# Sorting and keeping a row group's neighbour lists in one go, ahead of the next group's first words

## What was changed

The order of VectorE's work is changed, with the places that depend on it. At the end of a group all eight one-hot matrices are made in one go (before: three there, and five after the next group's first `extract`), and the first half of the ranks and the sorted lists are kept right there (before: at the next group's tiles 0 and 1). In the groups with four or six early openings, these come one tile later, and the store of an early sum follows, at the latest in the next group's first tile. In stage "a" the last group's sorting and the steps behind it get earlier places on TensorE and VectorE.

```diff
-            EARLY_TILES = {0: (), 2: (1, 4), 4: (0, 1, 3, 4), 6: (0, 1, 2, 3, 4, 5)}
+            EARLY_TILES = {0: (), 2: (1, 4), 4: (1, 2, 4, 5), 6: (1, 2, 3, 4, 5, 6)}
...
-                multiply_units(pe, "a", [(0.6, place_max, BEFORE, 1), (1.2, place_max, BEFORE, 2), (2, count, LAST), (4, spread_ranks, LAST, 0),
-                                         (4, sort_lists, LAST), (4.6, spread_ranks, LAST, 1), (4.8, place_max, BEFORE, 3)]
-                               + [(place, place_max, BEFORE, 4 + n) for n, place in enumerate((5.6, 6.4, 7.4, 8.2))]
-                               + [(place, place_max, LAST, s) for s, place in enumerate((10, 12, 13.8, 15.4, 17, 18.4, 19.4, 20.4))], second_banks_free)
+                multiply_units(pe, "a", [(0.6, place_max, BEFORE, 1), (1.2, place_max, BEFORE, 2), (1.4, count, LAST), (2.2, spread_ranks, LAST, 0),
+                                         (2.2, sort_lists, LAST), (2.4, spread_ranks, LAST, 1), (4.8, place_max, BEFORE, 3)]
+                               + [(place, place_max, BEFORE, 4 + n) for n, place in enumerate((5.2, 5.9, 6.6, 7.3))]
+                               + [(place, place_max, LAST, s) for s, place in enumerate((9, 10.2, 11.4, 12.6, 13.8, 14.8, 15.6, 16.4))], second_banks_free)
...
-                                for n, g, half, of in early_at(u, t - 2):
+                                for n, g, half, of in early_at(u, t - 2) if t >= 2 else early_at(u - 1, t + ST - 2):
...
                         if u >= 2:
-                            if t == 0:
-                                hots(u - 1, HOTS, ST)
-                                keep_ranks(u - 1, 0)
-                            if t == 1:
-                                keep_lists(u - 1)
                             if t == 2:
                                 keep_ranks(u - 1, 1)
...
                         if t == ST - 1 and u < NG - 1:
                             sort_started(u)
+                            hots(u, HOTS, ST)
+                            keep_ranks(u, 0)
+                            keep_lists(u)
                             if u == 0:
-                                hots(u, HOTS, ST)
-                                keep_ranks(u, 0)
-                                keep_lists(u)
                                 keep_ranks(u, 1)
...
-                    (4, sort_started, LAST), (4.2, reduce_max, BEFORE, 3), (6, hots, LAST, HOTS, ST), (6, keep_ranks, LAST, 0), (6, keep_lists, LAST),
-                    (6, keep_ranks, LAST, 1), (6.2, reduce_max, BEFORE, 4), (7, reduce_max, BEFORE, 5), (7.8, reduce_max, BEFORE, 6),
-                    (8.8, reduce_max, BEFORE, 7), (10, take_moments, BEFORE), (11.2, scale_rows, BEFORE))
-                    + tuple((place, reduce_max, LAST, s) for s, place in enumerate((11.4, 12.8, 14.6, 16.2, 17.8, 19.2, 20.2, 21.2)))
-                    + ((22, place_slots, dve, v, 0), (22.6, take_moments, LAST), (24, scale_rows, LAST))
-                    + tuple((place, reduce_sum, dve, v, 0, s) for s, place in enumerate((29.4, 31.8, 33.4, 35.4, 37.2, 38.6, 40, 41)))
+                    (3, sort_started, LAST), (3, hots, LAST, HOTS, ST), (3, keep_ranks, LAST, 0), (3, keep_lists, LAST),
+                    (3, keep_ranks, LAST, 1), (4.2, reduce_max, BEFORE, 3), (5.2, reduce_max, BEFORE, 4), (6.2, reduce_max, BEFORE, 5), (7.2, reduce_max, BEFORE, 6),
+                    (8.2, reduce_max, BEFORE, 7), (9.4, take_moments, BEFORE), (10.4, scale_rows, BEFORE))
+                    + tuple((place, reduce_max, LAST, s) for s, place in enumerate((10.6, 11.8, 13, 14.2, 15.4, 16.4, 17.2, 18)))
+                    + ((18.8, place_slots, dve, v, 0), (19.2, take_moments, LAST), (20.4, scale_rows, LAST))
+                    + tuple((place, reduce_sum, dve, v, 0, s) for s, place in enumerate((26.4, 28.8, 30.4, 32.4, 34.2, 35.6, 37, 38)))
```

## The program it belongs to

```python
# layer 0: maximum over the neighbours, residual, layer norm
m = max over j with adj[i, j] != 0 of x[j]        # 0 where a row has no neighbour
x = layernorm(x + m)
# layer 1: two sum layers, residual, layer norm
def layer(h, w_self, w_neigh):
    return relu(h @ w_self.T + (A @ h) @ w_neigh.T)   # A = adj as float
x = layernorm(x + layer(layer(x, w_self_0, w_neigh_0), w_self_1, w_neigh_1))
```

## The kernel as it stood

| what | value |
|---|---|
| time, median of 3 runs | 1725.58 us (1725.01 to 1725.82) |
| profiled execution | 1728.7 us |
| its span | 1727.1 us |
| mean granted TensorE clock | 0.882 |
| busy: PE (TensorE) | 1372.3 us, 79% |
| busy: DVE (VectorE) | 1116.0 us, 65% |
| busy: POOL (GpSimd) | 966.6 us, 56% |
| busy: ACT (ScalarE) | 705.7 us, 41% |
| indirect gathers of the first stage (POOL) | 584, of 1040 ns each |

### Its profile

How to read it: one execution, slowest core, us unless ns; L and a number is a source line. 1 busy time by engine, 2 the same in 40 slices (tenths; PEclk the granted TensorE clock), 3 DMA queues, 4 the chain that set the end, 5 groups by cost and what they waited for, 6 DMA issues and landing times. The chain is left out here.

```text
span 1727.1 us, 33212 instructions
## 1 busy us (share of the span) xinstructions
PE 1372.3 (79%) x12040; PEld 811.3 (47%) x12048; DVE 1116.0 (65%) x3588; ACT 705.7 (41%) x1254; POOL 966.6 (56%) x976
## 2 busy tenths in 40 slices
PE   4766686585774985956659899996998699999996
PEld 2444464464553653645435455443554344444442
DVE  3476787878888878888787665442333584555551
ACT  5979788497486584874800000000121001110111
POOL 1007757667477476575773760774675277377500
PEclk9877887697887997978879999998899899999998
DMA  8989999799699797996831220211443112232211
GB/s 346 421 342 405 395 409 397 291 401 392 258 401 371 275 400 283 371 403 261 326 97 49 61 59 14 49 49 50 102 117 101 37 45 73 61 73 69 67 31 31
DMA packets 110139, 362.04 MB, mean 210 GB/s; under 512 B 35104, under 2 KB 76832, under 8 KB 93600
## 3 DMA queue, kind: packets, MB, share of 16 engines
q1 hardware_dynamic: 70528, 292.04, 43.4%
q0 software_dynamic: 29984, 61.66, 12.1%
q10 hardware_dynamic: 9472, 6.29, 1.1%
HBM read 342.88 MB, written 17.04 MB: 208 GB/s over the span
## 5 line engine op out<-in xcount | busy, mean ns | idle before, releaser
L797 POOL DMA_INDIRECT sb_gathered<-in_x,sb_lists x584 | 607.1, 1040 | 403.5 <-issue 350.7
L733 ACT ACTIVATE sb_deg_junk<-sb_adj_rows,sb_deg_bias 128x1024 fp8e4<-128x1024 int32 x512 | 581.2, 1137 | 44.4 <-DMA sb_adj_rows<-in_adj 30.9
L222 PE MATMUL ps_bank<-sb_adj_rows,sb_feat_hi 128*128 128x512 fp8e4 x1392 | 418.0, 382 | 31.3 <-DVE sb_adj_rows L184 18.3
L222 PE MATMUL ps_bank<-sb_adj_rows,sb_feat_lo 128*128 128x512 fp8e4 x1392 | 417.1, 381 | 0.0
L557 PE MATMUL ps_bank<-sb_adj_rows,sb_row_pack 128*128 128x342 fp8e4 (+1 forms) x1536 | 292.0, 345 | 75.6 <-DMA sb_adj_rows<-in_adj 50.9
L184 DVE TENSOR_SCALAR sb_adj_rows<-sb_adj_t_bits 128x512 uint16<-128x512 uint16 x696 | 163.3, 301 | 186.4 <-PE ps_bank L222 177.0
L557 PEld LDWEIGHTS ps_bank<-sb_adj_rows,sb_row_pack 128*128 128x128 bf16 x1536 | 153.2, 105 | 169.8 <-issue 78.6
L222 PEld LDWEIGHTS ps_bank<-sb_adj_rows,sb_feat_hi 128*128 128x128 f16 x1392 | 136.0, 98 | 190.5 <-issue 22.2
L222 PEld LDWEIGHTS ps_bank<-sb_adj_rows,sb_feat_lo 128*128 128x128 f16 x1392 | 137.0, 98 | 167.1 <-issue 4.9
L333 POOL DMA_INDIRECT sb_gathered<-layer_out,sb_sum_work x146 | 150.6, 1032 | 96.0 <-issue 90.1
L333 POOL DMA_INDIRECT sb_gathered<-hidden_product,sb_sum_work x146 | 158.4, 1085 | 57.5 <-issue 43.3
(11 more groups left out here) (206 smaller groups left out, 1376.6 us busy)
## 6 DMA issues: line engine op xcount, KB each, us to landing
sb_adj_rows<-in_adj SPq DMA_DIRECT2D x128, 2048.0 KB
sb_gathered<-in_x,sb_lists POOLq DMA_INDIRECT x584, 3.0
sb_x1c<-layer_out SPq DMA_DIRECT2D x32, 256.0 KB, 3.2
layer_out<-sb_m_nat ACTq DMA_DIRECT2D x8, 512.0 KB, 13.1
out<-sb_hid SPq DMA_DIRECT2D x16, 256.0 KB, 2.6
sb_gathered<-layer_out,sb_sum_work POOLq DMA_INDIRECT x146, 2.6
sb_gathered<-hidden_product,sb_sum_work POOLq DMA_INDIRECT x146, 2.6
sb_feat_hi<-in_x SPq DMA_DIRECT2D x8, 256.0 KB, 16.4
```

The source lines that it names most:

```text
L222: last = nc.tensor.matmul(bank[banks[g]][:, :], feat[:, u * ST + k, :], open_bits[n % OB][:, k, BPB * g:BPB * (g + 1), :].bitcast(fp8).rea ...
L733: a(nc.scalar.activation(deg_junk[c % 2][:, :], adj_rows[t % 2][:, c * DP:(c + 1) * DP], ACT.Square, bias=deg_bias[:, :], accum_out=deg_pa ...
L797: pool.indirect_dma_start(gathered[0:rows, G_AT[s] + n, :], None, x, bass.IndirectOffsetOnAxis(ap=lists[par][0:rows, s, k:k + 1], axis=0), ...
```

## On the chip

Change in run time: -2.3%.

The changed kernel took 1686.24 us (median of 4 runs, 1684.51 to 1688.38), the one before 1725.63 us (4 runs): a ratio of 0.9773, 95% interval 0.9761 to 0.9785, or 39.4 us less. This is inside the range of the prediction and 17.8 us under its likeliest time; the gain is almost twice the 21.6 us that it named.

What follows compares the result with a forecast made beforehand. The prediction saw no single bound in the first stage (VectorE busiest, 86 of 100 us) and TensorE in stage "a"; counting half of VectorE's 47.4 us of waits, about 22 us less, gave 1704 us, 1682 to 1724 in 8 of 10 cases.

Steps and rivals of the forecast that it cites:

- Stage "a" is bound by TensorE: Behind the first stage: TensorE busy 100 of 100 us, new places worth nothing, the first stage's gain reaches the end.
- The gathers lead by some 8 us a group: First stage: lists are ready earlier, but gathers still wait for a buffer part; lead some 8 us a group, an estimate.
- The lead covers most of the 39.6 us of waits for gathered rows: First stage: earlier gathers cover most of VectorE's 6.6 us a group of waiting for gathered rows, 39.6 over six.
- The loads leave little room: First stage: loads at a DMA share of 0.95, so half of VectorE's 47.4 us of waits counts, about 22 us.
- A second part of the gain: First stage: VectorE's 7.8 us of waits for sorting multiplications, which TensorE did only after the early opening, can go.
- The other side: First stage: some 6 us more ahead of the first extract sets the loads' pace, six turns, 1762 us; chance of slower 0.13.

## Review

### Why the forecast had the right direction and about half the size

**The main cause.** The kernel is 39.4 us faster because the neighbour lists are ready before VectorE goes back to the next group's words, so that GpSimd starts its gathers 7.6 us earlier in each group (35.6 us behind the sort's start instead of 43.2, means of six groups), and VectorE no longer waits for gathered rows: these waits fell from 39.6 to 3.2 us in six groups, and the first stage is 39.7 us shorter. Moving only the keeping of the lists from the next group's second tile to its first, in the kernel before, gave 1687.5 us against 1686.2 for the whole change. Putting only that back in the changed kernel gave 1716.1 us, with 31.6 us of these waits.

**How the loop works.** In a group, VectorE sorts, keeps the lists, and goes on with the next group's tiles; GpSimd gathers by the lists; half a group later VectorE needs the first gathered rows. The gathers of a group take some 96 to 98 us from first to last start whenever they begin. So the delay from the start of the sort to the first gather, which is VectorE's own order of work, comes back to VectorE as a wait in the same group. Over the six turns from group 1's sort to the first multiplication of stage "a", the mean delay and the mean length of a turn were as follows. Delay and turn are from one profiled execution each (of the second row, the slowest of its four, 1719.0 us), the time is the median; the three middle rows were timed beside 1724.8 us for the kernel before.

| kernel | sort's start to first gather, us | a turn, us | time, us |
|---|---|---|---|
| before | 43.2 | 114.5 | 1725.6 |
| after, with the lists kept late | 42.6 | 113.3 | 1716.1 |
| before, with the early openings later | 41.5 | 112.8 | 1715.5 |
| before, with the lists kept early | 36.2 | 108.1 | 1687.5 |
| after | 35.6 | 108.1 | 1686.2 |

Of the 7.0 us of delay that the early lists alone save, 6.4 us come back in the length of a turn, and six turns of 6.4 us are 38 us. The whole change has no shorter turn in the mean than the early lists alone, as its turns differ both ways: from group 1 to group 2 one is longer by 6.0 us, and between groups 3 and 6 three are shorter by 1.8 us each.

**Step by step.**

- *Stage "a" is bound by TensorE, the last group's new places are worth nothing, and what the first stage wins reaches the end.* This held. With the old places in the changed kernel the time was 1685.4 us, and TensorE was busy 301 of 313 us of that stage with either set of places.
- *The gathers lead by some 8 us a group, held back by a buffer part that is reduced only after the first words.* This held: 7.6 us in the mean of six groups. In the turn from group 5 to group 6 it was 10.2 us, although the lists came 20.5 us earlier; GpSimd then waited 11.92 us for that reduction.
- *The lead covers most of the 39.6 us of waits for gathered rows.* It covered 36.4 us of them.
- *The loads leave little room (a DMA share of 0.95), so only half of VectorE's 47.4 us of waits (39.6 for gathered rows, 7.8 for the sorting multiplications) is counted.* This is the step that failed, and it halved the gain. (Half of 47.4 is 23.7; the forecast took off 21.6.) The 0.95 came from one window, 700 to 800 us, that lies between two stops of the loads: from 682 to 694 us they moved 12 GB/s, from 700 to 760 us 404 GB/s. Over three turns the share was 0.89 at 345 GB/s, which leaves some 77 us in six turns of 116 us, an estimate, more than all of the 47.4; after the change it was 0.94 at 372 GB/s. Behind the stop of the same turn the rate was 404 GB/s again, but the stop was 6 us instead of 12. At 404 GB/s throughout, the 120 MB of three turns (345 GB/s for 348 us) would need some 297 us, an estimate; the kernel before took 348 us, the one after 326. The Trainium skill's page "DMA: Bandwidth & Descriptors", section "Where 436 GB/s comes from", puts the ceiling of the SBUF ports at 435 GB/s, and has about 358 GB/s of HBM for each core as what binds transfers between HBM and SBUF. The 404 GB/s measured here, on one core, are below the first and above the second.
- *A second part of the gain is VectorE's 7.8 us of waiting for the sorting multiplications behind the early one.* As a term of its own it was worth next to nothing, and most of it did not go: 5.0 us of these waits are left in the six groups, 4.67 of them in one. With only the lists kept early, 7.4 us stayed, and the time was within 1.3 us of the whole change. Sorting in one go shortens the three turns between groups 3 and 6 by another 1.8 us each (108.6 against 110.4), but lengthens the turn from group 1 to group 2 (110.5 us from sort to sort against 104.5).
- *The other side: some 6 us more work ahead of the first `extract` sets the pace of the loads in each turn.* The first `extract` did come 5.4 us later, but TensorE's third tile started 4.1 us earlier, as it no longer had an early multiplication in front of it. The cost was hidden.

**What was not it.** TensorE's wait of up to 10 us for the early opening looks like the largest hole in the turn. With the lists alone kept early it stayed at 32.2 us of the 37.9 before, and the time fell by 37.2 us. With the openings alone a tile later it fell to 11.9 us, but TensorE's wait for the one-hot matrices rose from 19.9 to 45.8 us; the time fell by 9.2 us, about what the 3.3 us of earlier gathers in three turns make.

**What stays open.** Why VectorE's sort waits longer in the turn from group 1 to 2 when it is done in one go was read only from the trace (TensorE reached the sorting multiplications after its second tile's words, and VectorE stood for 4.67 us), not tried by itself. Nor was it tried what holds the loads at their stop, or why the changed kernel with the lists kept late has turns 1.2 us shorter than the kernel before, with a delay only 0.6 us shorter.

### What to carry to other kernels

List the waits of the busiest engine by what ended them, add them up per turn, and follow each to the issue that it waits for: if that issue hangs on the same engine's own order, moving that one step earlier can return the whole wait, here 37 us for one call moved by a tile. The Trainium skill's page "Perfetto Trace Analysis", section "Optimization Strategy", advises the same, to find the gaps on the engine of interest and make what they wait for start sooner; the runs here agree (36.4 of 39.6 us of gaps gone, 39.4 us won). Discount such a sum for another limit only by that limit's share over whole turns (here 0.89), not over one window that misses its stops (0.95), and don't take an off-path engine's longest hole (TensorE's 37.9 us) for the price.

### What the runs showed of the hardware that was not expected

Behind a stop of the loads the DMA engines moved 404 GB/s at a share of 1.01 in both kernels (700 to 760 us before, 690 to 730 us after), while over three turns they moved 345 GB/s before and 372 after. And gathers can land late: in the kernel before, in each of groups 1 to 5, VectorE's wait for the group's first part ended 8.0 to 9.3 us after the last of its 17 gathers had started (from 605.86 to 615.14 us in group 4), while the profile's median from issue to landing was 3.0 us for these gathers; in the kernel after that median was 5.2 us.
